# Moving the reciprocals of the softmax sums from VectorE to GpSimd, as a power of -1

**Trace summary.** The page is one execution under the profiler, slowest core; times in us unless marked ns, Lnnn a source line. Parts: engine busy times, 40 slices in busy tenths (PEclk is TensorE's granted clock), DMA queues, the critical chain, the costliest instruction groups (busy, mean ns, idle before and its releaser), DMA issues.

```text
span 556.9 us, 12283 instructions
## 1 busy us (share of the span) xinstructions
PE 512.9 (92%) x4010; PEld 350.3 (63%) x4010; DVE 417.5 (75%) x1141; ACT 359.1 (64%) x1120; POOL 332.4 (60%) x480
## 2 busy tenths in 40 slices
PE   2999889988999799999999999999999999999895
PEld 1555445544566466677666776666776666777784
DVE  5488788999997877877888787788787778873111
ACT  2578678787676666776677776776777667772000
POOL 0112268988999436766555775555766557662663
PEclk9999999999999999999999999999999999999999
DMA  8997230023101303444343434334444334312874
GB/s 240 263 363 240 44 76 11 2 42 93 54 2 4 109 14 75 119 88 106 79 103 77 100 95 91 91 77 79 104 88 106 79 70 110 78 32 31 241 222 133
DMA packets 76540, 56.11 MB, mean 101 GB/s; under 512 B 28864, under 2 KB 74816, under 8 KB 76352
## 3 DMA queue, kind: packets, MB, share of 16 engines
q1 hardware_dynamic: 69328, 45.51, 29.8%
q0 software_dynamic: 6144, 9.44, 10.0%
q10 hardware_dynamic: 1008, 0.39, 0.3%
HBM read 38.82 MB, written 13.34 MB: 94 GB/s over the span
## 4 chain that ended last, share of the span: by engine, by line
PE 54%; DVE 19%; POOL 11%; issue 8%; ACT 4%; DMA 3%; SPq 0%; POOLq 0%; DVEq 0%; ACTq 0%
PE psum L1348 14%; PE psum L1359 10%; PE psum L1327 5%; PE psum L1329 5%; PE psum L1328 5%; PE psum L1379 4%; DVE small L1095 3%; DVE queries L1012 3%; POOL work L516 3%; PE psum L1218 2%; POOL work L572 2%; POOL work L535 2%; DVE work L1004 2%; POOL work L533 2%; POOL work L574 2%
## 5 line engine op out<-in xcount | busy, mean ns | idle before, releaser
L516 POOL TENSOR_SCALAR work<-work,small 128x32 f32<-128x32 f32 (+15 forms) x224 | 111.4, 506 | 113.0 <-DVE small L1101 112.7
L768 ACT ACTIVATE work<-psum,small 128x512 f32<-128x512 f32 (+3 forms) x256 | 132.1, 526 | 12.6 <-DVE small L1095 11.5
L1095 DVE TENSOR_REDUCE small<-psum 128x2 f32<-128x832 f32 (+15 forms) x128 | 92.4, 722 | 36.0 <-PE psum L1331 33.7
L1348 PE MATMUL psum<-constants,work 128*128 128x128 f32 x640 | 96.3, 280 | 5.0 <-POOL work L516 3.7
L1348 PEld LDWEIGHTS psum<-constants,work 128*128 128x128 f32 x640 | 69.3, 141 | 33.3 <-issue 16.4
L1359 PE MATMUL psum<-work,values 128*64 128x256 f32 x640 | 80.8, 381 | 2.5 <-DVE work L1112 1.6
L1287 PE MATMUL psum<-work 128*128 128x512 f16 x320 | 79.0, 379 | 1.2 <-ACT queries L614 1.2
L776 ACT ACTIVATE work<-psum 128x512 f32<-128x512 f32 (+3 forms) x128 | 56.1, 438 | 35.2 <-PE psum L1348 34.9
L1112 DVE COPY work<-psum 128x512 f32<-128x512 f32 (+3 forms) x128 | 62.0, 484 | 17.3 <-PE psum L1348 15.1
L1327 PE MATMUL psum<-keys_t,queries 128*128 128x448 f16 (+15 forms) x256 | 69.9, 279 | 2.4 <-DVE queries L1012 1.4
L1329 PE MATMUL psum<-keys_t,queries 128*128 128x448 f16 (+15 forms) x256 | 69.9, 279 | 0.0
(11 more groups left out here) (141 smaller groups left out, 948.3 us busy)
## 6 DMA issues: line engine op xcount, KB each, us to landing
work<-in_L_ffn_w_gate_dram SPq DMA_DIRECT2D x32, 192.0 KB, 3.1
work<-in_L_ffn_w_up_dram SPq DMA_DIRECT2D x32, 192.0 KB, 3.7
work<-in_L_ffn_w_down_dram SPq DMA_DIRECT2D x32, 192.0 KB, 3.9
moe_sums<-queries SPq DMA_DIRECT2D x1, 4224.0 KB, 19.7
work<-moe_sums SPq DMA_DIRECT2D x32, 128.0 KB, 2.4
queries<-in_L_attn_h_dram SPq DMA_DIRECT2D x4, 512.0 KB, 11.7
queries<-in_L_attn_w_o_dram SPq DMA_DIRECT2D x2, 1024.0 KB, 16.8
token_rows<-work SPq DMA_DIRECT2D x1, 2048.0 KB, 8.0
```

The lines of the kernel that those rows point to most:

```text
L516: pool.tensor_scalar(x, x, rinv[:, g % 4, s:s + 1], 1.0, ALU.mult, ALU.mult).then_inc(s_nrm[s], 1)
L768: ins = act.activation(PR[g % 4][:, s, 0:n], bank[:, 2 * (g % 2) + s, 0:n], ACT.Exp, bias=nmax[:, g % 4, s:s + 1], accum_out=sums[:, g % 4 ...
L1095: dve.tensor_reduce(nmax[:, g % 4, :], bank[:, x:x + 2, 0:keys(t)], AX.X, ALU.max, negate=True)\
L1348: ins = pe.transpose(bank[:, 4 + s, k * P:(k + 1) * P], PR[g % 4][:, s, k * P:(k + 1) * P], ident)
```

**Timings so far.**

| what | value |
|---|---|
| median of 3 runs | 561.19 us (559.68 to 562.28) |
| the profiled execution, its own time | 558.72 us |
| its span in the trace | 556.9 us |
| busy in the span: TensorE, VectorE, ScalarE, GpSimd | 512.9, 417.5, 359.1, 332.4 us |
| the same from 330 to 430 us of the span | 97.61, 80.23, 73.07, 62.57 us |
| granted TensorE clock, mean of the span | 0.998 |

**Task.**

```python
x = L0_attn_h
xn = _layernorm(x, axis=-1)

# attention, B, S = 4, 512; 16 heads
attn = jnp.einsum('bhqd,bhkd->bhqk', q_full, k_full) * scale
attn = jnp.where(causal[None, None], attn, -jnp.inf)
attn_weights = jax.nn.softmax(attn, axis=-1)
out = jnp.einsum('bhqk,bhkd->bhqd', attn_weights, v)
attn_out = out.transpose(0, 2, 1, 3).reshape(B, S, H * V_HEAD) @ w_o

# experts: top 8 of 64, at most 64 tokens each
hmid = jax.nn.silu(gate) * up
yb = jnp.einsum('ecf,efh->ech', hmid, w_down)

x = x + attn_out + ffn_out
```

**Modification.** GpSimd no longer waits for VectorE's reciprocal. It waits for the exponential, raises the one or two columns of sums that it needs to the power of -1 (exponents from two columns that are set to -1.0 once), and waits for its own result before it multiplies. VectorE keeps a reciprocal of one column in the 32 units of `DVE_NORM`, for the half that it normalises, on a semaphore of its own; in the other 96 units it does nothing more between exponential and transpose.

```diff
@@ semaphores
-        s_sc, s_max, s_exp, s_rin = (sem(n) for n in ("s_sc", "s_max", "s_exp", "s_rin"))
+        s_sc, s_max, s_exp, s_rin, s_rinv, s_ones = (sem(n) for n in ("s_sc", "s_max", "s_exp", "s_rin", "s_rinv", "s_ones"))
@@ gpsimd
             pool.memset(small[:, 40:41], 1.0).then_inc(s_warm, 1)
+            pool.memset(small[:, 24:26], -1.0).then_inc(s_ones, 1)
...
             def norm(g):
                 _, t, _ = unit(g)
+                pool.wait_ge(s_exp, g + 1)
+                n = 1 if t in DVE_NORM else 2
+                pool.tensor_tensor(rinv[:, g % 4, 0:n], sums[:, g % 4, 0:n], small[:, 24:24 + n], ALU.pow).then_inc(s_rin, 1)
                 pool.wait_ge(s_rin, g + 1)
-                for s in range(1 if t in DVE_NORM else 2):
+                for s in range(n):
                     x = PR[g % 4][:, s, 0:keys(t)]
                     pool.tensor_scalar(x, x, rinv[:, g % 4, s:s + 1], 1.0, ALU.mult, ALU.mult).then_inc(s_nrm[s], 1)
...
+            pool.wait_ge(s_ones, 1)
             norm(0)
@@ vector
             def recip(g):
                 _, t, _ = unit(g)
-                dve.wait_ge(s_exp, g + 1)
-                dve.reciprocal(rinv[:, g % 4, :], sums[:, g % 4, :]).then_inc(s_rin, 1)
                 if t in DVE_NORM:
-
+                    dve.wait_ge(s_exp, g + 1)
+                    dve.reciprocal(rinv[:, g % 4, 1:2], sums[:, g % 4, 1:2]).then_inc(s_rinv, 1)
                     x = PR[g % 4][:, 1, 0:keys(t)]
-                    dve.wait_ge(s_rin, g + 1)
+                    dve.wait_ge(s_rinv, normed_by_dve(g))
                     dve.tensor_scalar(x, x, rinv[:, g % 4, 1:2], None, ALU.mult).then_inc(s_nrmv, 1)
```

**Forecast.** It took TensorE, busy 97.6 of 100 us in the attention loop, as the bound. From 561 us it took 8 for stalls on GpSimd and added 2 for waits behind: 555 us, range 547 to 574.

**After the run.** The edit cost 2.2% of the run time.

The changed kernel takes 574.02 us (median; 572.52 to 576.04), the kernel before 560.8 us in the same comparison: a ratio of 1.0225, with a 95% interval of 1.019 to 1.0261 (the ratios here and below aren't quotients of the two medians; here that would be 1.0236). It is 13.2 us slower.

The account below looks back on a forecast made before the run.

Parts of the forecast that it names:

- whether the power fits: On GpSimd in the attention loop: 128 powers raise its work from 62.6 to about 82 us per 100, more but not full.
- The size: GpSimd's power of two columns: estimated at 0.4 to 0.6 us, from a 32-column normalisation of 289 ns, nearly all fixed cost.
- The room: GpSimd in the attention loop: 62.6 us of work per 100 us, filled by some 38 powers of about 1 us or more.
- The other side that the prediction named: GpSimd's queue becomes the limit if a power takes about 1 us or more: near 575 us; slower had chance 0.26.
- The gain of 8 us: TensorE's waits for GpSimd's normalisation in the attention loop: an earlier start wins 4 to 10 us, about 8.
- The 15.6 us of idle weight loads: Weight loads of TensorE's probability transposes: idle 15.6 us in 28 places for GpSimd's normalisation, 3.7 us on the matmul row.
- most of the stalls: TensorE's 28 stalls for GpSimd's normalisation: most should go, since GpSimd could begin about 2 us earlier in the unit read.
- 2 us for waits that come up behind: TensorE in the attention loop: 2 us taken back from the gain for other waits that appear behind the removed ones.
- The reciprocals were late by VectorE's order of work: VectorE in one unit: reciprocal at 379.13 us, sums read out at 376.44, behind a row maximum that had waited for scores.
- The 96 reciprocals that VectorE lost: VectorE in the attention loop: 96 reciprocals of 0.15 us dropped, 14 us, claimed to be mostly slack.

**Why the prediction was wrong.**

**The main cause.** One power of two columns keeps GpSimd busy for 0.70 us where nothing holds it up, and for 0.81 us in the mean, and the normalisation that reads it starts 0.10 us behind it. In the turns of the loop in which GpSimd normalises all eight halves, its own list with four powers takes 10.25 us without a wait for another engine, where the turn took 9.42 us before with TensorE busy throughout; so GpSimd sets the turn there, and these turns make nearly all of the loss. Shown by putting a multiplication in the power's place, with the same operands, waits and order: 290 ns in place of 811, and 560.5 us in place of 574.0.

**The step that failed: whether the power fits.** The prediction gave a power 0.4 to 0.6 us, and said that GpSimd would be full only at about 1 us. Both were off.

- The size: 0.69 to 0.74 us for two columns, in a stretch without waits. The estimate took the fixed cost from a 32-column multiplication (289 ns) and allowed little for the power itself. The multiplication of two columns, measured later, takes 290 ns, so the power's own arithmetic is over half of its 0.70 us.
- The room: it was read from a mean over 100 us, in which GpSimd had 62.6 us of work. That mean mixes turns. In a turn without VectorE's help GpSimd had 6.59 us of work of 9.42; four powers of 0.71 us make 9.43, already the whole turn, and the steps between instructions bring it to the measured 10.25. The room for a power was not 1 us but, estimated from these two turns, (9.42 - 10.25 + 4 x 0.71) / 4 = 0.5 us, with its handoff of 0.10 us paid; a power of 0.4 to 0.6 us would have been at the edge of it. Only the turns in which VectorE takes some halves had more room, and there the change cost almost nothing (-0.12 to +0.14 us a turn).

The other side that the prediction named, GpSimd's queue as the limit and about 575 us, is what happened, at 0.7 to 0.8 us for a power and not at 1. That its figure lies so near to the measured 574.0 us is chance, since it was thought of for a dearer power.

**The gain of 8 us was not there either.** With GpSimd multiplying by the sums themselves, so that no reciprocal stood in its way, the kernel took 563.7 us, 1.0056 (1.0021 to 1.0091) of the time before. Three things were misread.

- The 15.6 us of idle weight loads were taken for 8 us of TensorE's time. The loads run ahead of the matmuls, and the matmul row had waited only 3.7 us for GpSimd. In the place from which the prediction read that TensorE stood for 0.82 us, this was the weight load; the matmul row stood for 0.37 us:

```profile
380.29 1.09 PE L1348 MATMUL psum<-constants,work 128*128 128x128 f32 x8 [0.37 <-POOL work L516]
```

- Nor did most of the stalls go: without any power the loads still waited 10.2 us for GpSimd, in 16 places, where it had been 28.
- Those 3.7 us were replaced, not won. With a cheap multiplication in place of the power, the matmul row waited no more for GpSimd, and 4.1 us for VectorE's copy of the transposes before (0.2 us before the change); the loop was 1.1 us shorter. Without any operation there, it waited 7.9 us for that copy, and the loop was 2.9 us longer. In the units that both engines normalise, VectorE had always started first, by 0.06 us in the place looked at; let go earlier, GpSimd started first in 15 of the 32, and VectorE's normalisation went from a mean of 462 to 601 ns, with the copy behind it. When GpSimd was made to wait in those units alone, VectorE was back at 462 ns, and the loop took 303.2 us in place of 306.7 (303.8 before). The prediction had taken 2 us for waits that come up behind; they took nearly all.

This is where the Trainium skill could have been read: "SBUF — State Buffer", the section "Who interferes with whom", says that GpSimd and some of VectorE's operations exclude each other on a shared pair of ports, and that the order of issue decides which of them blocks. The traces agree on the order: the one that began second is longer. VectorE took 0.79 us for 480 columns where GpSimd had begun just before it, and 0.47 where it began first; GpSimd took 0.94 us where VectorE had begun just before it, and 0.66 in the mean without the power, where it no longer began just behind.

**What was right.** The reciprocals were late by VectorE's order of work in the unit that was looked at, and GpSimd's wait of 112.7 us for them went. But its waiting as such did not go: it waited 30.9 us for the exponential after the change, where the powers filled its time, and 106.6 us without a power. The 96 reciprocals that VectorE lost were mostly slack, as predicted: with a free or cheap operation on GpSimd in their place the loop was 0.6 to 1.1 us shorter at best, in one execution of each.

**What stays open.** Of the 13.2 us, 7.0 come from GpSimd's time alone, as a spare power in the kernel before showed (568.1 us against 561.1). That the rest is the 0.10 us handoff in the full turns is read from the timelines (10.25 against 9.73 us a turn) and wasn't tried by itself; it may also be that each normalisation comes later because its own power stands ahead of it.

**What to carry to other kernels.**

Before work goes to an engine with idle time, take the turn in which that engine is fullest, add the new instructions with the handoff between dependent ones, and compare with the turn of the engine that sets the pace; the mean over many turns promises room that the full ones don't have. A wait on the critical engine is won only if nothing comes up behind it; look which engine it would wait for next. An engine that is let go earlier may begin ahead of one that it had always followed, so ask which of the two then holds up the other.

**What was not expected of the hardware.**

- A power on GpSimd has a high price for few elements: 0.55 us for one column and 0.70 us for two where nothing held it up, against 290 ns for a multiplication of two columns.
- A GpSimd instruction behind a scatter is shown as starting while the scatter still runs (501.49 against 500.33 + 1.64), and is then longer: 1.23 us for the power. This lifts its mean to 0.81 us.
- GpSimd's normalisation of 512 columns had a mean of 986 ns before and 706 ns after the change. Before, it always began just behind VectorE's; after, it mostly ran apart from it or began ahead of it.
